# A two-layer conditioned transformer on eight cores: another prologue, gate rows by DMA, and one modulation step less

**Profile.** The page is one execution under the profiler, slowest core; times in us unless marked ns, Lnnn a source line. Parts: engine busy times, 40 slices in busy tenths (PEclk is TensorE's granted clock), DMA queues, the critical chain, the costliest instruction groups (busy, mean ns, idle before and its releaser), DMA issues.

```text
span 278.6 us, 5338 instructions; the slowest of 8 cores (276.9 to 278.6 us)
## 1 busy us (share of the span) xinstructions
PE 247.7 (89%) x1875; PEld 188.8 (68%) x1875; DVE 178.0 (64%) x397; ACT 153.5 (55%) x301; POOL 99.5 (36%) x87
## 2 busy tenths in 40 slices
PE   0438889999999998999999988899999998999996
PEld 0128877774565574678899987776666564878995
DVE  4365465986675878318684746988888875057451
ACT  6061652776875857675225165468888578570320
POOL 4300000957996941102312003929990002012120
PEclk9999999999999999999999999999999999999999
DMA  5985000236554113000000000055000000000101
GB/s 85 272 242 133 12 2 0 92 97 191 163 159 87 36 40 102 4 1 2 0 2 0 0 2 1 1 153 169 27 1 4 1 4 2 2 0 2 42 0 45
DMA packets 11593, 15.19 MB, mean 55 GB/s; under 512 B 3168, under 2 KB 8772, under 8 KB 11568
## 3 DMA queue, kind: packets, MB, share of 16 engines
q1 hardware_dynamic: 11568, 14.85, 19.5%
HBM read 14.12 MB, written 0.59 MB: 53 GB/s over the span
## 4 chain that ended last, share of the span: by engine, by line
PE 49%; issue 14%; DVE 14%; POOL 10%; DMA 5%; SPq 4%; ACT 2%; DVEq 0%; ACTq 0%; POOLq 0%
PE ps L582 15%; PE ps L704 6%; PE ps L721 5%; PE ps L766 5%; PE ps L688 4%; DVE mx L1064 4%; PE ps L626 4%; POOL w_fc L1202 3%; DMA probs<-L_cond_b_ada 2%; PE ps L583 2%; POOL w_stage L1198 2%; SPq L566 2%; PE ps L605 1%; DMA w_stage<-L_cond_fc_b 1%; POOL hid L1220 1%
## 5 line engine op out<-in xcount | busy, mean ns | idle before, releaser
L1064 DVE TENSOR_REDUCE mx<-ps 128x1 f32<-128x512 f32 x128 | 82.2, 682 | 24.2 <-PE ps L688 24.0
L888 ACT ACTIVATE probs<-ps 128x512 f32<-128x512 f32 x128 | 71.5, 598 | 29.2 <-PE ps L704 29.0
L704 PE MATMUL ps<-q_stack,k_stack 128*128 128x512 f32 x128 | 54.3, 440 | 0.9 <-DMA q_stack<-hid 0.9
L688 PE MATMUL ps<-k_stack,q_stack 128*128 128x512 f32 x128 | 49.3, 402 | 2.1 <-ACT q_stack L857 2.1
L704 PEld LDWEIGHTS ps<-q_stack,k_stack 128*128 128x128 f32 x128 | 23.6, 188 | 17.0 <-issue 12.0
L721 PE MATMUL ps<-probs,v_sb 128*32 128x256 f32 x512 | 34.3, 385 | 0.0
L582 PE MATMUL ps<-hpost,w_fc 128*128 128x256 f32 x216 | 31.6, 286 | 0.7 <-DVE hpost L1032 0.7
L766 PE MATMUL ps<-w_fc,hid 128*128 128x288 f32 x216 | 30.4, 297 | 0.4 <-DVE hid L1126 0.4
L582 PEld LDWEIGHTS ps<-hpost,w_fc 128*128 128x128 f32 x216 | 28.6, 191 | 3.1 <-issue 1.6
L766 PEld LDWEIGHTS ps<-w_fc,hid 128*128 128x128 f32 x216 | 29.1, 188 | 0.8 <-issue 0.8
L1207 POOL TENSOR_TENSOR rstd<-veps,neghalf 128x2 f32<-128x2 f32 x8 | 5.6, 697 | 64.9 <-DVE veps L1005 64.9
(11 more groups left out here) (138 smaller groups left out, 406.5 us busy)
## 6 DMA issues: line engine op xcount, KB each, us to landing
w_stage<-L_cond_W_fc SPq DMA_DIRECT2D x4, 576.0 KB
w_stage<-L_cond_fc_w SPq DMA_DIRECT2D x4, 576.0 KB
uf<-L_cond_ada_w SPq DMA_DIRECT2D x3, 576.0 KB
probs<-L_cond_W_ada SPq DMA_DIRECT2D x2, 576.0 KB
q_stack<-hid SPq DMA_DIRECT2D x64, 2.0 KB
w_stage<-L_cond_W_qkv SPq DMA_DIRECT2D x2, 432.0 KB
residual<-x SPq DMA_DIRECT2D x2, 288.0 KB, 6.4
uf<-L_cond_W_ada SPq DMA_DIRECT2D x1, 576.0 KB
```

Source lines behind the costliest of these rows:

```text
L688: mm(ps[:, :], q_stack[:, i, p, q0:q0 + P], k_stack[:, p, :], start=True, stop=True).then_inc(done, 1)
L704: mm(ps[:, :], k_stack[:, p, P * kt:P * (kt + 1)], q_stack[:, :, p, :], start=True, stop=True).then_inc(done, 1)
L888: fn(probs[:, n % 2, t % GROUP, :], ps[:, :], ACT.Exp, scale=SCALE).then_inc(free, 1)
L1064: v.tensor_reduce(mx[:, G % MX_RING, qt, 2 * pp + i:2 * pp + i + 1], ps[:, :], AX.X, ALU.max, negate=True).then_inc(free, 1)
```

**Old kernel.**

| | before |
|---|---|
| time, median of 3 runs | 280.86 us (280.01 to 281.14) |
| the profiled execution: its time, its span | 280.41 us, 278.6 us |
| spans of the eight cores | 276.9 to 278.6 us |
| PE, PEld busy | 247.7 us (89%), 188.8 us (68%) |
| DVE, ACT, POOL busy | 178.0, 153.5, 99.5 us (64%, 55%, 36%) |
| granted TensorE clock, mean of the core | 1.00 |
| DMA moved | 15.19 MB, mean 55 GB/s |

**Computes.**

```python
# x: (8, 512, 288) float32, c: (8, 288); two layers of this form, H = 16 heads of 18
# layer 0: layernorm without weights, bias on qkv, tanh gelu; layer 1: with ln weights, exact gelu
def layer(x, c):
    sh_a, sc_a, g_a, sh_m, sc_m, g_m = split(silu(c) @ W_ada + b_ada, 6)   # 288 -> 6 * 288
    h = layernorm(x) * (1 + sc_a) + sh_a
    q, k, v = split(h @ W_qkv + b_qkv, 3)                                   # 288 -> 3 * 288
    x = x + g_a * (softmax(q @ k.T / sqrt(18)) @ v @ W_proj + b_proj)
    h = layernorm(x) * (1 + sc_m) + sh_m
    return x + g_m * (gelu(h @ W_fc1 + b_fc1) @ W_fc2 + b_fc2)              # 288 -> 1152 -> 288
```

**Change tried.**

- The qkv weights of layer 0 are loaded and split in two steps: q's and k's 576 columns first, V's 288 columns by loads of their own (`v_load`, `v_split`) behind them. The high parts of q and k are copied by POOL (before: by ACT), V's by ACT; all low parts are DVE's. The first low part stands ahead of the modulation's `ada_t` in the list.
- The identity and the conditioning vector are loaded from ACT's queue.
- `warm`: 14 fp32 products of 256 columns ahead of the first `ada_row` and 7 behind the first `ada_t`, of constant data, into a bank that nobody reads then.
- Gate rows go from one partition of `ada_rows` to all 128 of `gate` by a DMA; PE's product and ACT's copy go away.
- Layer 1's modulation is made in two parts, of 2 and 4 chunks. The weights of the second part are loaded together at step 13 into `uf` and, for the tail rows, `xn`; they were loaded one pair at step 13 and one at 21.

```diff
-ADA_PARTS = (((0, 1), (2, 3, 4, 5)), ((0, 1), (2, 3), (4, 5)))
+ADA_PARTS = (((0, 1), (2, 3, 4, 5)), ((0, 1), (2, 3, 4, 5)))
...
-    steps = [("ada_c",), ("ada_load", 0, 0), ("w_load", 0, W_QKV0), ("w_load", 0, W_QKV1), ("w_load", 0, W_QKV_TAIL), ("x_load",),
-             ("ada_load", 0, 1), ("ada_load", 0, 2), ("b2_load",)]
+    steps = [("ada_c",), ("ada_load", 0, 0), ("w_load", 0, W_QKV0), ("w_load", 0, W_QKV1), ("w_load", 0, W_QKV_TAIL)]
+    steps += [("v_load", c) for c in QKV] + [("x_load",), ("ada_load", 0, 1), ("ada_load", 0, 2), ("b2_load",)]
     steps += [("stats", 0, 0, 0), ("stats", 0, 0, 1), ("aggr", 0, 0, 0), ("q_zero",), ("sel_set",), ("ln", 0, 0, 0)]
-    steps += [("ada_row", 0, 0), ("tr", 0, 0, 0), ("ada_t", 0, 0), ("w_split", 0, W_QKV0), ("mod", 0, 0, 0), ("split", 0, 0, 0),
-              ("w_split", 0, W_QKV1), ("w_split", 0, W_QKV_TAIL)]
-    steps += [("stats", 0, 0, 2), ("stats", 0, 0, 3), ("aggr", 0, 0, 1), ("ln", 0, 0, 1)]
+    steps += [("warm", 14), ("ada_row", 0, 0), ("tr", 0, 0, 0), ("w_split", 0, W_QKV0), ("ada_t", 0, 0), ("warm", 7), ("mod", 0, 0, 0)]
+    steps += [("w_split", 0, W_QKV1), ("split", 0, 0, 0), ("w_split", 0, W_QKV_TAIL)]
+    steps += [("stats", 0, 0, 2), ("stats", 0, 0, 3), ("aggr", 0, 0, 1), ("ln", 0, 0, 1)] + [("v_split", c) for c in QKV]
...
-    return layer == 0 and chunk in (W_QKV0, W_QKV1)
+    return layer == 0 and chunk in QKV
...
-     (20, ("ada_row", 1, 1)), (21, ("ada_gate", 1, 2)), (22, ("ada_t", 1, 1)), (21, ("ada_load", 1, 2)), (28, ("ada_row", 1, 2)),
-     (29, ("ada_gate", 1, 5)), (30, ("ada_t", 1, 2)), (14, ("ada_ln", 0)), (31, ("ada_ln", 1)), (31, ("b2_gate", 1))],
+     (13, ("ada_load", 1, 2)), (28, ("ada_row", 1, 1)), (29, ("ada_gate", 1, 2)), (29, ("ada_gate", 1, 5)), (30, ("ada_t", 1, 1)), (14, ("ada_ln", 0)), (31, ("ada_ln", 1)), (31, ("b2_gate", 1))],
...
+        ada_main = [uf[:, 4 * C * n:4 * C * (n + 1)].rearrange("p (k n) -> p k n", k=2) for n in range(2)]
+        ada_tail = xn[:, :, :].rearrange("p t n -> p (t n)")[:, 0:2 * C]
+
+        def ada_part_of(layer, pair, k):
+
+            if layer and pair and k < 2:
+                return ada_main[pair - 1][:, k, :], slice(0, P)
+            if layer and pair:
+                rows = slice(SIDE * (pair - 1), SIDE * (pair - 1) + TAIL + 1)
+                return ada_tail[rows, :], rows
+            rows = slice(0, P if k < 2 else TAIL + 1)
+            return ada_bufs[2 if layer else pair][rows, k, :], rows
...
+            w, first = W[layer], 0
+            if layer_start(layer, chunk):
+                cols = slice(2 * C, 3 * C) if of_v else slice(0, 2 * C)
+                parts, bias, first = [w["qkv"][0][:, cols]], w["b_qkv"][cols], cols.start
...
-            sp.dma_start(csil[0:TAIL, 0, 2:3], cond[0, 2 * P:C].rearrange("(p o) -> p o", o=1)).then_inc(cond_in, 16)
...
+            def load_v(chunk):
+                for cols, rows, src in chunk_dmas(0, chunk, of_v=True):
+                    sp.dma_start(w_stage[rows, chunk, cols], src).then_inc(wv_in[chunk], 16)
...
+                elif kind == "ada_gate":
+                    layer, ch = args
+                    part, j = ada_part(layer, ch)
+                    taken_out(sp, "ada_row", layer, part)
+                    sp.dma_start(gate[:, layer, ch // 3, :], ada_rows[32 * j:32 * j + 1, None, 0:C].to_broadcast([1, P, C])).then_inc(gate_in, 16)
...
+                if kind == "warm":
+
+                    pe.wait_ge(qk_ones, 1)
+                    for _ in range(args[0]):
+                        mm(ps_bank[NBANK - 1][:, 0:HALF], qk_hi[:, 0, 0, 0:P].bitcast(F32), qk_hi[:, 0, 1, :].bitcast(F32), start=True, stop=True)
...
-                        rows = P if k < 2 else TAIL + 1
                         for j, ch in enumerate(ADA_PARTS[layer][part]):
                             b0 = C * (ch % 2)
-                            last = mm(ps[32 * j:32 * (j + 1), 0:C], csil_bc[0:rows, k, 0:32], ada_buf(layer, ch // 2)[0:rows, k, b0:b0 + C],
-                                      start=(k == 0), stop=(k == 2))
+                            w, rows = ada_part_of(layer, ch // 2, k)
+                            last = mm(ps[32 * j:32 * (j + 1), 0:C], csil_bc[rows, k, 0:32], w[:, b0:b0 + C], start=(k == 0), stop=(k == 2))
                     last.then_inc(done, 1)
-                elif kind == "ada_gate":
-                    layer, ch = args
-                    part, j = ada_part(layer, ch)
-                    taken_out(pe, "ada_row", layer, part)
-                    n = 32 * len(ADA_PARTS[layer][part])
-                    ps, done = bank_to_fill(pe, *step)
-                    mm(ps[:, 0:C], ident[0:n, 32 * j:32 * j + 1].to_broadcast([n, P]), ada_rows[0:n, 0:C], start=True, stop=True).then_inc(done, 1)
...
+                        pe.wait_ge(wv_low, len(QKV))
...
+            nc.scalar.dma_start(ident[:, :], ident_in).then_inc(const_in, 16)
+            act.wait_ge(zeroed, 1)
+            nc.scalar.dma_start(csil[:, 0, 0:2], cond[0, 0:2 * P].rearrange("(k p) -> p k", p=P), allow_slow_non_contiguous=True).then_inc(cond_in, 16)
+            for row in (0, SIDE):
+                nc.scalar.dma_start(csil[row:row + TAIL, 0, 2:3], cond[0, 2 * P:C].rearrange("(p o) -> p o", o=1)).then_inc(cond_in, 16)
...
-                    fn(gate[:, layer, ch // 3, :], ps[:, 0:C], ACT.Copy).then_inc(free, 1)
-                elif kind == "w_split" and layer_start(*args):
-                    layer, chunk = args
-                    act.wait_ge(*chunk_in(layer, chunk))
-                    fn(w_qkv[:, chunk, :], stage(layer, chunk)[:, 0:3 * C], ACT.Copy).then_inc(w_high, 1)
-                elif kind == "w_split" and args == (0, W_QKV_TAIL):
-                    act.wait_ge(*chunk_in(*args))
-                    fn(w_qkv[0:KT_TAIL, 4, :], stage(*args)[0:KT_TAIL, 0:3 * C], ACT.Copy).then_inc(w_tail_step, 1)
+                elif kind == "v_split":
+                    chunk = args[0]
+                    rows, k = (slice(0, KT_TAIL), 4) if chunk == W_QKV_TAIL else (slice(0, P), chunk)
+                    act.wait_ge(wv_in[chunk], 16 * len(chunk_dmas(0, chunk, of_v=True)))
+                    fn(w_qkv[rows, k, 2 * C:3 * C], w_stage[rows, chunk, 2 * C:3 * C], ACT.Copy).then_inc(wv_high, 1)
...
-                    dve.wait_ge(w_high, chunk + 1)
-                    v.tensor_tensor(w_qkv[:, 2 + chunk, :], stage(layer, chunk)[:, 0:3 * C], w_qkv[:, chunk, :].bitcast(F32),
-                                    ALU.subtract).then_inc(w_low, 1)
-                elif kind == "w_split" and args == (0, W_QKV_TAIL):
-                    dve.wait_ge(*chunk_in(*args))
-                    dve.wait_ge(w_tail_step, 1)
-                    stacked = w_qkv[2 * TAIL:3 * TAIL + 1, 4, :]
-                    v.tensor_tensor(stacked, stage(*args)[2 * TAIL:3 * TAIL + 1, 0:3 * C], stacked.bitcast(F32), ALU.subtract).then_inc(w_tail, 1)
+                    if chunk == W_QKV_TAIL:
+                        dve.wait_ge(w_tail_step, 1)
+                        stacked = w_qkv[2 * TAIL:3 * TAIL + 1, 4, 0:2 * C]
+                        v.tensor_tensor(stacked, w_stage[2 * TAIL:3 * TAIL + 1, chunk, 0:2 * C], stacked.bitcast(F32), ALU.subtract).then_inc(w_tail, 1)
+                    else:
+                        dve.wait_ge(w_high, chunk + 1)
+                        v.tensor_tensor(w_qkv[:, 2 + chunk, 0:2 * C], w_stage[:, chunk, 0:2 * C], w_qkv[:, chunk, 0:2 * C].bitcast(F32),
+                                        ALU.subtract).then_inc(w_low, 1)
+                elif kind == "v_split":
+                    chunk = args[0]
+                    dve.wait_ge(wv_in[chunk], 16 * len(chunk_dmas(0, chunk, of_v=True)))
+                    dve.wait_ge(wv_high, chunk + 1)
+                    rows, high, low = (slice(2 * TAIL, 3 * TAIL + 1), 4, 4) if chunk == W_QKV_TAIL else (slice(0, P), chunk, 2 + chunk)
+                    v.tensor_tensor(w_qkv[rows, low, 2 * C:3 * C], w_stage[rows, chunk, 2 * C:3 * C], w_qkv[rows, high, 2 * C:3 * C].bitcast(F32),
+                                    ALU.subtract).then_inc(wv_low, 1)
...
+                    chunk = args[1]
+                    pool.wait_ge(*chunk_in(0, chunk))
+                    if chunk == W_QKV_TAIL:
+                        g.tensor_copy(w_qkv[0:KT_TAIL, 4, 0:2 * C], w_stage[0:KT_TAIL, chunk, 0:2 * C]).then_inc(w_tail_step, 1)
+                    else:
+                        g.tensor_copy(w_qkv[:, chunk, 0:2 * C], w_stage[:, chunk, 0:2 * C]).then_inc(w_high, 1)
```

More of the change, by code:

```diff
@@ L62 @@
 CHUNKS = 11
+QKV = (W_QKV0, W_QKV1, W_QKV_TAIL)
 TAILS = (W_QKV_TAIL, W_PROJ_TAIL, W_FC1_TAIL)
@@ L86, in ada_part, with gates_until @@
     return next((n, part.index(ch)) for n, part in enumerate(ADA_PARTS[layer]) if ch in part)
+def gates_until(layer, part):
+    return sum(ch % 3 == 2 for a in range(layer + 1) for n, chunks in enumerate(ADA_PARTS[a]) if (a, n) <= (layer, part) for ch in chunks)
 def schedule():
```

(94 more changed lines are left out.)

8 lines of the change are left out of this document (1 added, 7 removed).

**Estimate beforehand.** Bounds: a serial chain until the first q and k products, then PE itself in layer 0's attention. Prologue 6 us and attention 4.0 make 10, kept at 9.2 for collisions: 271.7 us, range 268.8 to 275.5.

**Effect.** Change in run time: +2.4%.

The changed kernel takes 287.95 us (median of 4 runs, 285.56 to 288.36) beside 280.65 us for the kernel before: slower by 2.4%, ratio 1.0243, 95% interval 1.0216 to 1.0270. Times, ratios and intervals from here on are those of runs in the chip's fast state (a program sometimes runs in a slower one, as did one run of 301.94 us of the kernel before with the gate DMAs and one of 289.75 us of the changed kernel with three parts), and a ratio is made from all such runs, so it need not be the quotient of two medians. The profiled execution has a span of 286.2 us on its slowest core, core 2.

The account below looks back on a forecast made before the run.

Parts of the forecast that it names:

- 6 from the prologue: Up to layer 0's q and k: start 5.4 us earlier, fast rate about 1.5 more, V's splits give back about 1.
- 4 from work taken off PE in layer 0's attention: One modulation row step (1.70 us), its transposes (about 0.35) and four gate products (0.49 each) leave PE's chain: 4.0 us.
- 0.8 for collisions of larger loads with the small row-maximum transfers: Allowance on the whole sum: 10 us together, of which 9.2 is kept.
- the unread products: Prologue: run from about 1.7 us, they bring PE to its fast rate before the modulation weights land near 9.8.
- The strongest rival: Prologue: PE stays slow, q and k start 5.5 us behind, less attention's 4.0 gives 282.4 us; chance of slower 0.03.
- the 1.5 of the forecast for the rows: Prologue: layer 0's first modulation row products on PE take 1.7 instead of 3.2 us.

**Why the prediction of a gain was wrong.**

The forecast was 271.7 us, faster by 9: 6 from the prologue (the part up to the first q, k and v) and 4 from work taken off PE in layer 0's attention, less 0.8 for collisions of larger loads with the small row-maximum transfers. The kernel became 7.3 us slower.

**The main cause: the gate rows' DMA reads one partition 128 times.** This is the step of the forecast that failed: it counted what left PE (four products at 0.49 us; two of the four take 0.68 in the chain of waits before) and gave the DMAs in their place no price. Put alone into the kernel before, they made it 2.55% slower (287.2 us, interval 2.26 to 2.84%), as much as the whole change (2.43%). With PE's and ACT's gates put back into the changed kernel it took 278.93 us, 0.5% under the kernel before. And when each gate row was read from 32 partitions that hold equal rows, in four DMAs of 36 KB, these landed in 1.8 to 2.6 us instead of 6.9 to 9.9 for a whole row, and the kernel took 279.92 us. Two gate rows are 2 x 128 x 1152 bytes, 295 KB; from the first issue at 42.45 us to the landing at 53.0 us this is 28 GB/s, in a kernel whose loads of the prologue ran at 244 GB/s from 10 to 20 us.

The Trainium skill, page "SBUF — State Buffer", section "Door 1: The DMA port swizzle", gives a transfer whose partitions all lie behind one of the 16 ports 27.6 GB/s (measured there at 1 MiB). By it one row of 147 KB would take 5.3 us of pure transfer, an estimate, and the trace is near it: a row that was alone under way landed 6.9 us after its issue, where 36 KB from 32 partitions took 1.8 us in all. For the pair, 10.5 us in the trace, the same rate would give 10.7 us, an estimate, only if the rows went one after the other; they start at partitions 0 and 96, which by the section's formula lie behind different ports, and the second landed about 3.6 us after the first. How the two share the engines no run here shows.

**How 10 us of DMA became a loss on PE.** Three links can be read in the trace. First, POOL multiplies weights by the gates, and its chain of splits started at 53.1 instead of 48.8 us. Second, the second pair of gate rows (issued at 86.7 us) held the DMA engines, 73% busy at 47 GB/s from 90 to 96 us, and the loads behind it held SyncE: single issues took 2.33 and 4.84 us where most take 0.3 to 0.4. Third, the row maxima are issued by SyncE in list order behind those loads. They went out at 100.96 instead of 93.71 us, and PE was busy for 1.14 of the 6 us from 96 to 102. After the stop PE's granted clock was 0.50 from 102 to 108 us, the lower of its two levels (1.2 of 2.4 GHz), and a score product took 0.43 instead of 0.24 us in the chain of waits.

```profile
96.00:102.00 6.00, 5.63 (x51) 3.48 (x40) 4.97 (x11) 3.14 (x7) 4.83 (x4) 1.00 0.21 54
...
96.00:102.00 6.00, 1.14 (x8) 0.62 (x6) 0.92 (x2) 0.60 (x1) 4.61 (x5) 1.00 0.44 122
```

This is the same stretch of the kernel before and of the changed one (length, then busy us of PE, PEld, DVE, ACT, POOL, the clock, the DMA share and GB/s).

There was a smaller stop ahead of it: from 72 to 78 us PE was busy for 3.39 of 6 us, since row maxima issued at 72.13 us behind the merged modulation loads took 5.36 us to land. With layer 1's modulation made in three parts again this stop went away (6.00 of 6 us), and with the gates on PE it shrank (5.21). It took both parts of the change; how they work together there isn't shown. With three parts, or with the gate DMAs alone in the kernel before, PE stopped at 84 to 88 us instead, waiting for the last modulation weights behind a single gate row, and those kernels were as slow (287.6 and 287.2 us).

**The step of the prologue that failed: the conditioning vector.** The forecast had q and k start 5.4 us earlier, at 16.3 us; they started at 21.5, 0.3 earlier. It took from the diff that SyncE's loads start a microsecond earlier and missed what moved to make that so: the vector's loads of single elements went to ACT's queue beside the large loads and landed 6.0 to 7.8 us after issue instead of 2.0 to 2.1. ACT's exponential, DVE's steps behind it and even the layernorm, which follows them on DVE in list order, began at 10.1 instead of 3.4 us. With the gates on PE, putting the vector first on SyncE's queue brought the start to 17.3 us and the time from 278.93 to 275.51 us. Whether ACT's queue or the place behind the first large loads made it late wasn't separated. The Trainium skill, page "DMA: Bandwidth & Descriptors", section "Issuing engines are not separate DMA queues", says that DMAs of all issuing engines interleave on the same 16 DMA engines and that another issuer only saves issue time; the landing of 6 to 8 us agrees with the first half.

**What was right: the unread products.** The strongest rival was that PE would stay slow in spite of them. With the gates on PE and the vector first, the twelve row products took 1.77 us with the unread products and 3.23 without, q and k started at 17.30 and 19.91 us, and the kernel took 275.51 and 278.13 us. The 2.6 us are the 1.5 of the forecast for the rows and about 1 for what stands behind. The rival's own sum was loose: it took 0.96 us for an unread product from 3.23 / 6 us for 288 columns, which gives 0.48 for 256 columns. The fourteen took 8.64 us in the trace, 0.62 each. In the changed kernel itself the late vector spoiled part of this: on the profiled core PE ran out of unread products at 10.4 us and waited 1.5 us for the vector's copy, and on core 4, where it waited 2.4 us, the rows then took 3.23 us all the same.

**What was over-sized: PE's work in the attention.** It was taken as 4.0 us because PE was busy for 39.82 of 40 us there. With gates on PE again and the vector first, the merged row step and its transposes (2.05 us) should still have left the chain. But that kernel is 4.4 us ahead at the first q and k products (17.30 against 21.74), 5.4 ahead at the second modulation row step (35.85 against 41.23), 4.5 ahead at the layernorm behind the attention (104.19 against 108.69) and 4.4 ahead at the end (274.2 against 278.6). So the prologue's 6 us were nearly right once the vector was early again, and the attention added nothing: it lost 0.9. The chain of waits of that kernel shows who paces the stretch:

```profile
82.82 0.81 POOL w_fc L1254
...
87.58 2.00 SPq L560
...
90.71 1.60 DMA q_stack<-hid
92.35 0.79 PE ps L741
```

POOL works from 59.8 to 83.6 us without a pause of note, nearly all of it weight splits; SyncE then issues layer 1's qkv loads, some of which wait for them, and only then, at 90.08, the row maxima (93.71 before, 3.6 us earlier only). PE's matmuls waited 3.4 us for them, against 0.9 before. This reading of the chain says that PE was full and yet not alone in setting the pace: POOL and SyncE ran just behind it, and a PE that is earlier waits for them. No run with faster splits tested it. The merge alone, with the gates still by DMA, could not be told from none (ratios 1.0243 and 1.0263, intervals overlapping); in the kernel with gates on PE it wasn't tried, so its own price there stays open.

**What to carry to other kernels.**

Price a DMA by the partitions that it reads, not only by its bytes: rows spread from one partition to 128 came at 28 GB/s and held engines and issuer for all that stood behind it, while a 0.49 us product and a 0.41 us copy did the same work. When work goes to a queue, look at what shares the queue in list order and at the smallest transfer that everything waits for; here those were 2 KB of row maxima and 1 KB of conditioning vector. An engine that is 99% busy gives back what is taken from it only if no second engine runs as close behind: compare when each engine reaches the end of the stretch before adding up.

**What the runs showed of the hardware that had not been expected.**

- 147 KB inside SBUF lands in 6.9 us when read from one partition by a DMA that is alone under way, and in 9.9 us as the second of a pair. As four DMAs, each read from 32 partitions, each quarter lands in 1.8 to 2.6 us.
- A DMA that is held up holds the issuer too: SyncE spent 2.33 and 4.84 us on one load's issue each while the gate rows were under way, where such an issue took 0.94 us at most in the kernel before. One of 2.00 us stands in a kernel without gate DMAs too.
- 1 KB of single elements, issued from ACT behind the first large loads, took 6.0 to 7.8 us to land, and 1.6 to 2.1 us when SyncE issued it early.
- Stops of PE cost more than themselves: after 1.14 busy of 6 us the granted clock was 0.50 over the next 6 us, after 3.39 of 6 it was 0.72.
